# Three of five weight sums per layer moved from VectorE to accumulating DMAs, with other counts of split buffers

**Trace summary.** The page is one execution under the profiler, slowest core; times in us unless marked ns, Lnnn a source line. Parts: engine busy times, 40 slices in busy tenths (PEclk is TensorE's granted clock), DMA queues, the critical chain, the costliest instruction groups (busy, mean ns, idle before and its releaser), DMA issues. The chain is left out here.

```text
span 3251.9 us, 34531 instructions
## 1 busy us (share of the span) xinstructions
PE 2840.4 (87%) x12152; PEld 2299.7 (71%) x12152; DVE 2133.9 (66%) x2635; ACT 1093.8 (34%) x1563; POOL 874.9 (27%) x616
## 2 busy tenths in 40 slices
PE   7998788999999698979999995899979777767788
PEld 6876567788777576868888884777767666555666
DVE  4688868755797769742232124989956989999354
ACT  3333353224334343222111120333343334333354
POOL 1144424101352506000000000110116666666200
PEclk9999999999999899989999998999989889888899
DMA  7453235675543244654333337999942111122431
GB/s 253 149 181 136 97 103 169 231 237 179 178 170 118 104 125 160 223 173 180 142 142 144 153 142 187 205 223 205 235 150 76 39 39 45 39 71 94 156 110 45
DMA packets 200283, 472.12 MB, mean 145 GB/s; under 512 B 19762, under 2 KB 87346, under 8 KB 186100
## 3 DMA queue, kind: packets, MB, share of 16 engines
q1 hardware_dynamic: 191712, 422.20, 41.5%
q10 hardware_dynamic: 7204, 48.24, 3.6%
q0 software_dynamic: 1264, 0.34, 0.1%
HBM read 372.15 MB, written 98.57 MB: 145 GB/s over the span
## 5 line engine op out<-in xcount | busy, mean ns | idle before, releaser
L51 PE MATMUL enc_acc<-enc_b_hi,enc_w_hi 128*128 128x512 f32 x1792 | 723.3, 404 | 141.4 <-DVE enc_w_lo L517 138.8
L52 PE MATMUL enc_acc<-enc_b_lo,enc_w_hi 128*128 128x512 f32 x1792 | 713.0, 398 | 0.0
L53 PE MATMUL enc_acc<-enc_b_hi,enc_w_lo 128*128 128x512 f32 x1792 | 711.7, 397 | 0.0
L51 PEld LDWEIGHTS enc_acc<-enc_b_hi,enc_w_hi 128*128 128x128 f32 x1792 | 345.8, 193 | 244.7 <-issue 95.7
L517 DVE TENSOR_TENSOR enc_w_lo<-enc_w_raw,enc_w_hi 128x1024 fp32r<-128x1024 f32 x224 | 332.0, 1482 | 277.4 <-ACT enc_w_hi L402 277.3
L402 ACT ACTIVATE enc_w_hi<-enc_w_raw 128x1024 fp32r<-128x1024 f32 x224 | 236.8, 1057 | 628.0 <-PE enc_acc L53 334.8
L53 PEld LDWEIGHTS enc_acc<-enc_b_hi,enc_w_lo 128*128 128x128 f32 x1792 | 345.0, 193 | 74.2
L52 PEld LDWEIGHTS enc_acc<-enc_b_lo,enc_w_hi 128*128 128x128 f32 x1792 | 345.9, 193 | 71.0 <-issue 1.0
L512 DVE TENSOR_TENSOR enc_w_raw<-enc_w_raw 128x1024 f32<-128x1024 f32 x160 | 297.3, 1858 | 62.4 <-DMA enc_w_raw<-in_w_enc 61.5
L51 PE MATMUL sup_bank<-sup_w_hi,sup_a_hi 128*128 128x512 f32 x512 | 218.5, 427 | 114.6 <-POOL sup_a_lo L1302 93.7
L345 POOL TENSOR_TENSOR enc_b_tmp<-enc_block 128x1024 f32<-128x1024 f32 x32 | 96.4, 3012 | 589.2 <-DVE enc_b_lo L524 463.5
(11 more groups left out here) (188 smaller groups left out, 5151.7 us busy)
## 6 DMA issues: line engine op xcount, KB each, us to landing
enc_w_raw<-in_w_enc SPq DMA_DIRECT2D x384, 512.0 KB, 4.3
qkv<-proj_stage_d SPq DMA_DIRECT2D x32, 1024.0 KB, 3.9
attn_kk<-qkv SPq DMA_DIRECT2D x64, 512.0 KB, 18.0
qkv<-proj_stage_a ACTq DMA_DIRECT2D x24, 1024.0 KB, 3.9
proj_s_raw<-s SPq DMA_DIRECT2D x18, 1024.0 KB, 7.5
sup_a_raw<-attn SPq DMA_DIRECT2D x68, 256.0 KB, 3.2
s<-enc_block SPq DMA_DIRECT2D x64, 256.0 KB, 5.5
attn_q<-qkv SPq DMA_DIRECT2D x32, 512.0 KB, 15.2
```

Source lines behind the costliest of these rows:

```text
L51: nc.tensor.matmul(out, ah, bh, start=first, stop=False)
L52: nc.tensor.matmul(out, ah, bl, start=False, stop=False)
L53: return nc.tensor.matmul(out, al, bh, start=False, stop=last)
```

**Starting point.**

| | before |
|---|---|
| time, median of 3 runs | 3257.62 us |
| profiled execution | 3253.82 us, span 3251.9 us |
| busy: PE / DVE / ACT / POOL | 2840.4 / 2133.9 / 1093.8 / 874.9 us |
| 100 to 150 us (M4 of the first GEMM, one weight block an item) | 222 matmuls in 50 us, PEclk 1.00, DVE busy 32.95 us |
| 350 to 400 us (M2 of the second GEMM) | 131 matmuls in 50 us, PEclk 0.86, DVE busy 40.40 us |
| 1300 to 1350 us | 222 matmuls in 50 us, PEclk 1.00, DVE busy 36.85 us |

**Reference program.**

```python
def enc(W1, b1, g, be, W2, b2):
    h = jax.nn.gelu(_ln(x @ W1.T + b1, g, be), approximate=False)
    return (h @ W2.T + b2).reshape(Bsz, N, D)
sr = enc(er_W1, er_b1, er_g1, er_be1, er_W2, er_b2)
si = enc(ei_W1, ei_b1, ei_g1, ei_be1, ei_W2, ei_b2)
# then: complex attention over 4 slots, interference, a tower, and the recommendation head
```

**Modification.** The second block of a sum (M2, M5, M1) is no longer loaded into a raw slot of its own and added by VectorE: GpSimd issues a DMA that adds it onto the first block in its slot, three items ahead, once the first has landed. Such an item takes one raw slot instead of two. Differences (M7, M6) stay as they are. Split weights get three slots instead of two, split operands four instead of five. The encoder's semaphores are allocated by hand and cleared at the start of the next stage; two stores share one.

```diff
--- before.py
+++ after.py
...
-        SLOTS, RAWS, WS = 5, 4, 2
+        SLOTS, RAWS, WS, LEAD = 4, 4, 3, 3
...
+        raw_added = [sem(f"raw_added{i}") for i in range(2)]
...
+        stored = {q: sem(f"stored{q}") for q in ("C21", "C11", "C22")}
+        stored["C12"] = stored["C22"]
...
-                if len(W_OF[q]) > 1:
+                if raws(q) > 1:
                     n += ITEMS * (g if q >= p else g + 1)
-            return n + (i + 1 if len(W_OF[p]) > 1 else 0)
...
+        def raws(p):
+
+            return 2 if W_OF[p][-1] == ALU.subtract else 1
+
+        def added(p):
+            return W_OF[p][-1] == ALU.add
+
-                n += ITEMS * min(len(W_OF[q]), 2) * (g if q >= p else g + 1)
-            return n + i * min(len(W_OF[p]), 2)
+                n += ITEMS * raws(q) * (g if q >= p else g + 1)
+            return n + i * raws(p)
+
+        def additions(g, p, i):
+
+            n = i if added(p) else 0
+            for q in range(PRODUCTS):
+                if added(q):
+                    n += ITEMS * (g if q >= p else g + 1)
+            return n
...
+        def block_of(g, p, i, k):
+            name, fg, kp = W_OF[p][k], i // 4, i % 4
+            fi, kj = int(name[1]) - 1, int(name[2]) - 1
+            return w_enc[g * 32 + (2 * fi + fg) * 8 + 4 * kj + kp]
 
...
-                fg, kp = i // 4, i % 4
-                names = [n for n in W_OF[p] if isinstance(n, str)]
-                for k, name in enumerate(names):
+                for k in range(raws(p)):
                     r = raw_index(g, p, i) + k
                     if r >= RAWS:
 
...
+            def add_w(g, p, i):
+
+                if g < GEMMS and added(p):
+                    r, k = raw_index(g, p, i), additions(g, p, i)
+                    pool.wait_ge(raw_landed[r % RAWS], 16 * (r // RAWS + 1))
+                    if k >= 2:
+                        pool.wait_ge(raw_added[k % 2], 16 * (k // 2))
+                    nc.gpsimd.dma_start(in_slot(r), block_of(g, p, i, 1), accum_op=ALU.add).then_inc(raw_added[k % 2], 16)
+
+            for i in range(LEAD):
+                add_w(0, 0, i)
             for g, p, i in walk():
                 if g == GEMMS:
                     break
+                add_w(*((g, p, i + LEAD) if i + LEAD < ITEMS else (*after(g, p), i + LEAD - ITEMS)))
...
-                if len(W_OF[p]) > 1:
+                r = raw_index(g, p, i)
+                if raws(p) > 1:
                     act.wait_ge(w_sum, sums_w(g, p, i))
+                elif added(p):
+                    k = additions(g, p, i)
+                    act.wait_ge(raw_added[k % 2], 16 * (k // 2 + 1))
                 else:
-                    r = raw_index(g, p, i)
                     act.wait_ge(raw_landed[r % RAWS], 16 * (r // RAWS + 1))
                 if n >= WS:
                     act.wait_ge(mm_done, n - WS + 1)
...
             def sum_w(g, p, i):
-                if len(W_OF[p]) == 1:
+                if raws(p) == 1:
                     return
                 r = raw_index(g, p, i)
                 for k in (r, r + 1):
...
+        nc.clear_and_free_semaphores(SPENT)
+        SPENT.clear()
```

More of the change, by code:

```diff
@@ L53, in product @@
     return nc.tensor.matmul(out, al, bh, start=False, stop=last)
+SPENT = []
 def encoders(nc, xT, w_enc, b1, g1T, be1T, b2T, s_out):
@@ L61, in encoders, with sem @@
         m = Mem(nc, ctx, "enc")
+        def sem(name):
+            SPENT.append(nc.alloc_semaphore(f"enc_{name}"))
+            return SPENT[-1]
         blocks = [m.sb(f"block{i}", [P, 8, HALF]) for i in range(8)]
-        SLOTS, RAWS, WS = 5, 4, 2
+        SLOTS, RAWS, WS, LEAD = 4, 4, 3, 3
         b_hi = m.sb("b_hi", [P, SLOTS, 2, HALF], R32)
@@ L75, in encoders @@
         banks = [[m.bank(f"acc{s}{t}") for t in range(4)] for s in range(2)]
[L77 to L87, removed]
+        x_pair = [sem(f"x_pair{i}") for i in range(4)]
+        x_quad = {q: sem(f"x_quad{q}") for q in ("B12", "B21", "B22")}
+        raw_landed = [sem(f"raw_landed{i}") for i in range(RAWS)]
+        raw_added = [sem(f"raw_added{i}") for i in range(2)]
+        c_landed, const_set = sem("c_landed"), sem("const_set")
+        w_sum, w_hi_done, w_lo_done = sem("w_sum"), sem("w_hi_done"), sem("w_lo_done")
+        b_sum, b_hi_done, b_lo_done = sem("b_sum"), sem("b_hi_done"), sem("b_lo_done")
+        mm_done, ev_act, ev_dve = sem("mm_done"), sem("ev_act"), sem("ev_dve")
+        stored = {q: sem(f"stored{q}") for q in ("C21", "C11", "C22")}
+        stored["C12"] = stored["C22"]
+        sq_done, acc_done, stat_done = sem("sq_done"), sem("acc_done"), sem("stat_done")
+        act_stat, dve_stat = sem("act_stat"), sem("dve_stat")
+        centred, z_done, gelu_done = sem("centred"), sem("z_done"), sem("gelu_done")
         block = ctx.enter_context(nc.Block())
@@ L141, in sums_w @@
             for q in range(PRODUCTS):
-                if len(W_OF[q]) > 1:
+                if raws(q) > 1:
                     n += ITEMS * (g if q >= p else g + 1)
-            return n + (i + 1 if len(W_OF[p]) > 1 else 0)
+            return n + (i + 1 if raws(p) > 1 else 0)
         def sums_b(g, p, kp):
@@ L259, in load_w @@
                     owner[r] = (g, p, i, k)
-                    fi, kj = int(name[1]) - 1, int(name[2]) - 1
-                    sp.dma_start(in_slot(r), w_enc[g * 32 + (2 * fi + fg) * 8 + 4 * kj + kp]).then_inc(raw_landed[r % RAWS], 16)
+                    sp.dma_start(in_slot(r), block_of(g, p, i, k)).then_inc(raw_landed[r % RAWS], 16)
             def load_x(g, name):
@@ L312, in _ @@
                 store(GEMMS - 1, M3, 1, f)
-            for name in stored:
-                sp.wait_ge(stored[name], 2 * 8 * 16)
+            for name in ("C21", "C11", "C22"):
+                sp.wait_ge(stored[name], 2 * (16 if name == "C22" else 8) * 16)
             sp.wait_ge(c_landed, 6 * 16)
@@ L433, in evict @@
                         old = [q for q in ("C11", "C12", "C21", "C22") if WHERE[1][q] == WHERE[2][name]][0]
-                        act.wait_ge(stored[old], 8 * 16)
+                        act.wait_ge(stored[old], (16 if old in ("C12", "C22") else 8) * 16)
                     elif g:
```

**Effect.** About level: a run takes 0.31% more time than it did.

The changed kernel takes 3267.62 us (median of 16 runs, 3262.0 to 3271.96) against 3257.82 us before: a ratio of 1.0031, 95% interval 1.0023 to 1.0038. The forecast was 3206 us, faster.

A forecast was written before the change was run, and what follows sets the result against it. TensorE was taken to set the encoders' pace where fed, losing mostly waits for VectorE's low parts of weights, and granted clock. 3257.6 - 30 - 15 - 10 + 3 = 3206 us, range 3155 to 3262 us.

The forecast's parts named there:

- the third weight slot: M7 and M6: a third split-weight slot may give back 15 us of waits, less the fourth operand slot's cost.
- The sums on VectorE: M2 of the second and fourth GEMM: sums stand in the serial loop; 2 x 8 x 1.86 = 30 us saved.
- The start: At the kernel's start: a serial load and addition, with the clearing of semaphores, cost about 3 us.
- The named way to the other side: M2, M5, M1: slow or late accumulating transfers make items wait about 0.5 us each (48 us), ending near 3290 us.
- The clock: Encoders: the granted clock falls after long waits; fewer waits should return about 10 us.

**Why the prediction was wrong.**

Of the seven products of a GEMM, M2 is the first, M6 and M3 are the last two; an item is an eighth of a product. An operand slot holds an operand block split into its high and low part, a weight slot a split weight block.

**Main cause.** The change was forecast faster by 52 us and came out 10 us slower because of the operand slots, five made four to pay for the third weight slot. With the accumulating DMAs in place, five operand slots and two weight slots give 3235.2 us, four and two 3279.4, four and three (the change) 3267.6. So with the old slots the additions bring 21.8 us, the lost operand slot costs 44.2, and the third weight slot, tried with four operand slots alone, returns 11.8; the last two are known to some 6 us. The same trade of slots in the kernel before, with no accumulating DMA at all, costs 40.8 us (3297.8 against 3257.0).

**How the slot costs.** An operand's slot comes free when the item that last used it is done. With four slots the split for block k of the next product needs the very item that PE is at, and ScalarE's work is in order: the high parts of the weights, the means of layer norm and GELU stand behind the waiting split. Before, no split waited for PE; in the change 83 did, for 314.3 us. What such a wait costs depends on what stands behind it. At the end of M6 of the first GEMM ScalarE waited 6.88 us in front of that split, the means were read after M6's last matmul instead of 5.3 us ahead of the next product, and M3 took 52.4 us instead of 47.9. M3 of the fourth GEMM, with no means and no operand loads behind its last split, took 43.7 us before, after and in every other run. Moving the splits one item later in the walk, with the same four slots, gave 3224.0 us, and M3 of the first GEMM 47.0. So the place of the wait decides, and the cost does not follow from four slots alone. That run gains more in M2 of the second and fourth GEMM than the old buffers do (69.6 and 63.0 us against 76.8 and 77.4), so its 43.6 us are not the undoing of the slot's cost alone. The same move in the kernel before was not tried.

One loss it does not win back: M6 and M3 of the second GEMM took 88.4 us before, 88.1 with five operand slots and the additions, and 98.3 in the change and 98.9 with the later splits. In the change two 2 MB operand loads for the next GEMM go out 2.5 us after that M3's first matmul instead of 1.7 us ahead of it, and ScalarE then waits 15.7 us for a weight block behind them instead of 7.9. All six runs with four operand slots have these 2.5 us and 50.6 to 51.1 us for that M3, both with five the 1.7 us and 44.4 to 44.5. That the loads' place is the reason was read from the traces and not tried alone.

**The step that failed.** The prediction put the third weight slot, "less what the fourth operand slot costs", at 15 us of gain, and named the reason for the cost, ScalarE's wait for the last item, without pricing it. The third slot by itself was sized well (11.8 us); the net was -32.4 us. Of the 62 us between the forecast and the result 47 lie in this term, and 15 in the rest of the sum (30 + 10 - 3 = 37 us forecast, 21.8 measured with the old slots). The price could have been looked for before: ScalarE stood in front of the high parts of weights waiting for PE 98 times (334.8 us), so it already ran as far ahead of PE as free slots let it. By the kernel's counts, the split at item i asked with five slots for item i - 2, which the high part ahead of it had waited for already, and with four for item i - 1, one item more at every split.

**The sums on VectorE.** Right in place, too large in size. A sum was put at 1.86 us on the path in each of the eight items of M2 of the second and fourth GEMM, 15 us each; M2 gave 6.5 and 6.2. The kernel normalises in four of M2's eight items only, and the sums ahead of those four steps took 1.21 + 1.22 + 1.22 + 3.38 = 7.0 us before; with the old buffers these four items became 6.2 us shorter together. Leaving the second blocks out altogether, so that a sum costs nothing, gave no more in M2 (77.8 us against 76.9). With the sum gone the loop of normalising, GELU and the next high part, in two items also ScalarE's squares, still sets the item's time: normalising took 3.39 + 3.28 us, and the next low part then waited 4.43 us for its high part. The other gains of the additions lie in the products around it: with the old buffers M2, M4, M5 and M1 of the second GEMM take 230.1 us together against 242.0.

**The start.** Forecast at 3 us together with the clearing of semaphores. The first matmul came at 20.2 us instead of 12.3, since the first block must land before the second can be added, and the DMA engines were busy to 0.98 instead of 0.81 at the same 274 GB/s. With the first product's sums back on VectorE it came at 12.8 us, and the kernel took 3263.7 us; how much of the 7.4 us reaches the end is not settled: the medians give 3.9 us with overlapping intervals, the encoders of the profiled runs 6.5.

**The named way to the other side.** The prediction's strongest risk was late or slow accumulating transfers, 0.5 us in each of 96 items, ending near 3290 us; the 48 us added to the time before would be 3306, and how 3290 came about is not told. They did take longer, 6.4 us to land against 4.3, but with the old buffers the additions are a net gain of 21.8 us, start included. Without the second transfers at all the change takes 3235.1 us, 32.5 less; half of that (17.2 of 34.9 us in the profiled runs) lies in the start and the first product, and the figure also holds the loads left out, so what adding as such costs beyond a plain load stays an upper bound.

**The clock.** Forecast to return 10 us. Over M2 of the second GEMM the mean granted clock rose from 0.84 (355.4 to 438.8 us) to 0.87 (369.1 to 446.0 us in the change), over the whole profiled execution it did not (0.948 before, 0.946 in the change); its worth was not isolated.

**What to carry to other kernels.**

Taking a slot from one ring to feed another changes where an in-order engine waits: find the instruction whose wait moves, see what stands behind it in that engine's queue, and price that before the gain. When a ring must shrink, move its wait later in the walk in the same change; here the change took 10 us more than before, and with that move 33 us less. Work taken off a busy engine is worth only what shortens the loop that paces PE: count the items in which it stands in that loop, and read from the timeline of one item whether the loop has other members.

**What the runs showed of the hardware.**

A DMA that adds onto its destination in SBUF took the DMA engines twice as long per byte. The queue of plain loads fell by 50.34 MB and 4.5% of the engines' time (before: 422.20 MB, 41.5%), and the queue of the additions grew by 50.34 MB and 9.0% (before: 0.34 MB, 0.1%). It is the addition and not the queue: in the traces the median packet of 4096 bytes took 328 ns in the adding transfers, 159 ns in plain loads, and 159 ns also in the plain 256 KB transfer that GpSimd issues in the kernel before (64 packets).

One adding transfer took 6.4 us from issue to landing for 512 KB, a plain load 4.3, and kept GpSimd for 0.90 us (85.7 us in 96). The longer landing is not shown to be the addition's: plain transfers that GpSimd issues in the tower took as long, the largest and the smallest of six in the kernel before being

```profile
tower_post_row<-in_b_post POOLq DMA_DIRECT2D x1, 256.0 KB, 6.4
...
tower_w_col<-in_w POOLq DMA_DIRECT2D x1, 1.0 KB, 6.4
```

The Trainium skill, in "DMA: Bandwidth & Descriptors", section "Anatomy of one DMA — SWDGE (gpsimd) path", gives about 2.0 us plus the bytes at 436 GB/s for a transfer issued from GpSimd; an estimate by that is 3.2 us for 512 KB. The measured 6.4 us of the adding transfer do not fit it, and neither do the 6.4 us of the plain transfers of 1 and 256 KB.
